# A cross-attention block on 8 cores: earlier context parts, an earlier diagonal, merged token and column loads, and softmax sums from rounded parts

## The edit

- The context parts are taken earlier: with the new `CT_AT` the part of tiles 2 and 3 is split ahead of the first scores, not the second, and the last three parts one or two tiles earlier.
- `diagonal(0)`, which puts the maxima of half 0 on a diagonal, stands ahead of `context_r_low(5)` and no longer behind it.
- The six bias and mix columns come in the rows of the tokens, in one DMA instead of two.
- The sums over partitions no longer take `acc` in full precision. ScalarE rounds it, VectorE subtracts, and two single-pass matmuls with ones take the two parts. The parts lie where `c_b` and `top` were.
- The first query projection has its variance matmul behind one of its four input tiles, not two. `absorbed` waits for both query tiles of a half first and goes through the output tiles in its outer loop.

```diff
@@ -56,7 +56,7 @@
 
 CT_LOADS = ((0, 1), (1, 2), (2, 4), (4, 8), (8, 12), (12, 16))
 CT_PARTS = ((0, 1), (1, 2), (2, 4), (4, 6), (6, 8), (8, 10), (10, 12), (12, 14), (14, 16))
-CT_AT = (0, 1, 2, 4, 6, 8, 10, 12)
+CT_AT = (0, 0, 2, 4, 6, 7, 8, 10)
 LATE_QUERIES = 3
 LATE_ABSORBED = 5
 CR_LOADS = ((0, 4), (4, 8), (8, 12), (12, 16))
...
@@ -99,25 +99,34 @@
         qp_hi = place("qp_hi", [P, KT, HALVES * HC], F32R)
         qp_lo = place("qp_lo", [P, KT, HALVES * HC], F32R)
         qp_end = at[0]
-        x_t = place("x_t", [P, KT, TQ])
-        colt = place("colt", [P, 6, KT])
+        x_cols = place("x_cols", [P, KT * TQ + 6 * KT])
+        x_t = x_cols[:, 0:KT * TQ].rearrange("p (m t) -> p m t", m=KT)
+        colt = x_cols[:, KT * TQ:KT * TQ + 6 * KT].rearrange("p (n m) -> p n m", n=6)
         q_at = at[0]
         q_blk = place("q_blk", [P, KT, HPT, TQ])
         bk_at = at[0]
         bk_rep = place("bk_rep", [P, KT, P])
         at[0] = bk_at + 4 * 2 * HC
+        c_b_at = at[0]
         c_b = place("c_b", [P, HALVES, HC])
         shift = place("shift", [P, HALVES, HC])
+        top_at = at[0]
         top = place("top", [P, 2, HC])
         dg = place("dg", [P, 3, TRC])
         mx = place("mx", [P, 4])
-        ones = place("ones", [P, P])
+        ones_r = place("ones_r", [P, P], F32R)
+        ones = ones_r.bitcast(F32)
         avg = place("avg", [P, P])
         eps = place("eps", [P, 1])
         warm = place("warm", [P, 1])
         mix = place("mix", [P, 2, KT, 2])
         const = place("const", [P, 3 + HPT, P])
         assert at[0] <= nc.sbuf_top, (at[0], nc.sbuf_top)
+
+        acc_parts = []
+        for h, home in enumerate((c_b_at, top_at)):
+            at[0] = home
+            acc_parts.append(place(f"acc_parts{h}", [P, 2, HC], F32R))
 
         at[0] = ct_lo_at
         ct_raw = place("ct_raw", [P, NKT, KT, P])
...
@@ -255,7 +264,7 @@
 
         @block.sync
         def _(sp):
-            sp.dma_start(x_t[:, :, :], x).then_inc(S["in_x"], 16)
+            sp.dma_start(x_cols[:, :], x).then_inc(S["in_x"], 16)
             def query_weights(m):
                 sp.dma_start(wq_sb[:, m, :, :], wq[m]).then_inc(in_wq[m], 16)
 
...
@@ -365,10 +374,10 @@
                 pe.wait_ge(in_wkt[h], 16)
                 if h:
                     pe.wait_ge(S["qp_lo_set"], 2)
-                for i in range(MPH):
-                    m = h * MPH + i
-                    pe.wait_ge(S["q_set"], m + 1)
-                    for kt in range(KT):
+                pe.wait_ge(S["q_set"], (h + 1) * MPH)
+                for kt in range(KT):
+                    for i in range(MPH):
+                        m = h * MPH + i
                         last = pe.matmul(ps[:, 4 + kt, i * GC:(i + 1) * GC], wkt_sb[:, m, kt * P:kt * P + P],
                                          q_blk[:, m, :, :].rearrange("p j t -> p (j t)"), start=True, stop=True)
                         if i == MPH - 1 and kt % 2:
...
@@ -443,11 +452,13 @@
 
             def sums(h):
 
-                pe.wait_ge(S["acc_set"], h + 1)
                 if h == 0:
                     pe.wait_ge(S["u_act"], 1)
                     pe.wait_ge(S["u_dve"], 1)
-                pe.matmul(ps[:, (5, 7)[h], 0:HC], ones[:, :], acc[h][:, 0, :], start=True, stop=True).then_inc(S["sum_mm"], 1)
+                pe.wait_ge(S["acc_lo_set"], h + 1)
+                o = ps[:, (5, 7)[h], 0:HC]
+                pe.matmul(o, ones_r[:, :], acc_parts[h][:, 0, :], start=True, stop=False)
+                pe.matmul(o, ones_r[:, :], acc_parts[h][:, 1, :], start=False, stop=True).then_inc(S["sum_mm"], 1)
 
             def head_outputs(h):
 
...
@@ -533,9 +544,9 @@
             warm_up(WARM_UPS // 2)
             pe.wait_ge(S["cen_set"], 1)
             pe.wait_ge(S["zero_set"], 1)
-            queries(0, range(KT // 2))
+            queries(0, range(1))
             variances(0, 2)
-            queries(0, range(KT // 2, KT))
+            queries(0, range(1, KT))
             for m in range(1, MPH):
                 queries(m)
             warm_up(WARM_UPS // 3)
...
@@ -708,6 +719,10 @@
                     act.wait_ge(S["pv_mm"], g - SLOTS + 1)
                 act.activation(p_hi[:, g % SLOTS, :, :], sc[:, h, 2 * pair:2 * pair + 2, :], ACT.Copy).then_inc(S["p_hi_set"], 1)
 
+            def sum_high(h):
+                act.wait_ge(S["acc_set"], h + 1)
+                act.activation(acc_parts[h][:, 0, :], acc[h][:, 0, :], ACT.Copy).then_inc(S["acc_hi_set"], 1)
+
             def weight_part(name, part, half):
 
                 if part == 0:
...
@@ -717,7 +732,6 @@
                 o = slice(half * KT // 2, (half + 1) * KT // 2)
                 act.activation(w_parts[name][:, part, o, :], w_sb[name][:, o, :], ACT.Copy).then_inc(part_set[name], 1)
 
-            act.dma_start(colt[:, :, :], cols).then_inc(S["in_cols"], 16)
             act.wait_ge(S["eps_set"], 1)
             load_table(ACT.Sqrt)
             deviation(0)
...
@@ -726,8 +740,9 @@
             absorbed_high(0, 0)
             absorbed_high(0, 1)
             for t in range(NKT):
-                if t in CT_AT:
-                    context_t_high(CT_AT.index(t) + 1)
+                for i in range(len(CT_AT)):
+                    if CT_AT[i] == t:
+                        context_t_high(i + 1)
                 scores(0, t)
                 if t == LATE_ABSORBED:
                     absorbed_high(1, 0)
...
@@ -753,6 +768,8 @@
             probabilities(1, 1)
             high_parts(1, 1)
             for pair in range(2, PAIRS, 2):
+                if pair == 4:
+                    sum_high(0)
                 probabilities(1, pair)
                 probabilities(1, pair + 1)
                 high_parts(1, pair // 2 + 1)
...
@@ -761,6 +778,7 @@
             high_parts(1, SLOTS - 1)
             act.wait_ge(S["pv_mm"], PAIRS)
             act.activation(u_sb[:, 0, 0:2, :], ps[:, 4:6, 0:HC], ACT.Copy).then_inc(S["u_act"], 1)
+            sum_high(1)
             for pair in range(SLOTS, PAIRS):
                 high_parts(1, pair)
             for half in range(2):
...
@@ -940,6 +958,11 @@
                 if pair == PAIRS - 1:
                     dve.tensor_tensor(acc[h][:, 0, :], acc[h][:, 0, :], acc[h][:, 1, :], ALU.add).then_inc(S["acc_set"], 1)
 
+            def sum_low(h):
+                dve.wait_ge(S["acc_hi_set"], h + 1)
+                dve.tensor_tensor(acc_parts[h][:, 1, :], acc[h][:, 0, :], acc_parts[h][:, 0, :].bitcast(F32),
+                                  ALU.subtract).then_inc(S["acc_lo_set"], 1)
+
             def softmax_sums(h):
                 dve.wait_ge(S["sum_mm"], h + 1)
                 link(dve.reciprocal(rs[:, h, :], ps[:, (5, 7)[h], 0:HC]))
...
@@ -974,8 +996,9 @@
             absorbed_low(0, 0)
             absorbed_low(0, 1)
             for t in range(NKT):
-                if t in CT_AT:
-                    context_t_low(CT_AT.index(t) + 1)
+                for i in range(len(CT_AT)):
+                    if CT_AT[i] == t:
+                        context_t_low(i + 1)
                 if t == LATE_QUERIES:
                     for m in range(MPH, KT):
                         query_columns(m)
...
@@ -988,8 +1011,8 @@
                     context_r_low(CR_FIRST.index(t))
 
             context_r_low(4)
+            diagonal(0)
             context_r_low(5)
-            diagonal(0)
             context_r_low(6)
             running_maximum(1, 0)
             running_maximum(1, 1)
...
@@ -1042,6 +1065,7 @@
             low_parts(1, 2)
             less_maximum(1, 6)
             less_maximum(1, 7)
+            sum_low(0)
             for pair in range(3, SLOTS):
                 running_sum(1, pair)
                 if pair == SLOTS - 1:
...
@@ -1050,6 +1074,7 @@
             running_sum(1, PAIRS - 1)
             dve.wait_ge(S["pv_mm"], PAIRS)
             dve.tensor_copy(u_sb[:, 0, 2:4, :], ps[:, 6:8, 0:HC]).then_inc(S["u_dve"], 1)
+            sum_low(1)
             for half in range(2):
                 weight_rest("w_q", half)
             low_parts(1, SLOTS)
...
@@ -1265,7 +1290,7 @@
             pool.memset(avg[:, :], 1.0 / D).then_inc(S["avg_set"], 1)
             pool.memset(cen0[:, :, TQ:TP], 0.0).then_inc(S["zero_set"], 1)
             pool.memset(ones[:, :], 1.0).then_inc(S["ones_set"], 1)
-            pool.wait_ge(S["in_cols"], 16)
+            pool.wait_ge(S["in_x"], 16)
             pool.wait_ge(S["ones_set"], 1)
             pool.tensor_tensor(bk_rep[:, :, :], over(colt[:, BK, :], P), tiles_over(ones[:, :], KT), ALU.mult).then_inc(S["bk_set"], 1)
             for i, mu in enumerate((MU_K, MU_R)):
...
@@ -1354,7 +1379,7 @@
         b, i = divmod(c, CPB)
         ctx_b = a["ctx_1024"][b]
         tokens = a["x"][b, starts[i]:starts[i] + TQ]
-        m = {"x": tokens.T.reshape(KT, P, TQ).transpose(1, 0, 2), **shared,
+        m = {"x": np.concatenate([tokens.T.reshape(KT, P, TQ).transpose(1, 0, 2).reshape(P, KT * TQ), cols], 1), **shared,
```

(11 more changed lines are left out.)

## The computation

```
x: (2, 128, 512)   ctx: (2, 2048, 512)   16 heads of width 32, all float32
x = x + softmax((LN(x) Wq + bq)(ctx Wk + bk)^T / sqrt(32)) (ctx Wv + bv) Wo + bo
x = x + attn(LN(x))      # per token, heads against heads: softmax(Q) (softmax(K^T) V)
x = x + ffn(LN(x))       # sigmoid(xr W_r) * (relu(xk W_k)^2 W_v), xk and xr mix each token with the one before
```

## The kernel as it stood

| what | value |
|---|---|
| time, median of 3 runs (lowest, highest) | 153.76 us (153.4, 154.01) |
| the profiled execution's own time | 153.86 us |
| its span (slowest of 8 cores; the others 150.8 to 151.6 us) | 152.1 us |
| PE (TensorE matmuls) busy | 143.0 us, 94% |
| PEld (TensorE weight loads) busy | 138.4 us, 91% |
| DVE (VectorE) busy | 118.0 us, 78% |
| ACT (ScalarE) busy | 81.2 us, 53% |
| POOL (GpSimd) busy | 12.4 us, 8% |
| the chain that ended last | PE 76%, DVE 10%, DMA 5%, ACT 4%, issue 2% |

### One profiled run, no edit

One profiled execution on the slowest core, in us unless ns is written; L12 is line 12 of the kernel. 1 busy time (PEld: TensorE's weight loads), 2 busy tenths in 40 slices (PEclk: granted clock), 3 DMA queues, 4 the chain that ended last, 5 costly groups with the idle time before them and its releaser, 6 DMA issues.

```text
span 152.1 us, 3100 instructions; the slowest of 8 cores (150.8 to 152.1 us)
## 1 busy us (share of the span) xinstructions
PE 143.0 (94%) x1276; PEld 138.4 (91%) x1276; DVE 118.0 (78%) x220; ACT 81.2 (53%) x139; POOL 12.4 (8%) x33
## 2 busy tenths in 40 slices
PE   7979899998999999999999999999999899988990
PEld 7978899998998999999999999999999799855990
DVE  0446483879699999797499989999889669759882
ACT  3256445776687478731775692625662424655400
POOL 4100000000000000030000020247000100300000
PEclk9999999999999999999999999999999999999999
DMA  7799999996000000029999500351716000000000
GB/s 99 216 341 310 335 340 345 332 360 231 2 2 4 0 0 0 4 73 291 260 314 304 211 0 4 101 175 28 252 34 241 0 6 0 4 0 0 0 4 18
DMA packets 4333, 19.93 MB, mean 131 GB/s; under 512 B 864, under 2 KB 992, under 8 KB 2400
## 3 DMA queue, kind: packets, MB, share of 16 engines
q1 hardware_dynamic: 4176, 19.73, 41.7%
q10 hardware_dynamic: 144, 0.01, 0.1%
HBM read 19.68 MB, written 0.07 MB: 130 GB/s over the span
## 4 chain that ended last, share of the span: by engine, by line
PE 76%; DVE 10%; DMA 5%; ACT 4%; issue 2%; SPq 1%; DVEq 0%
PE ps L440 10%; PE ps L434 10%; PE ps L435 10%; PE ps L400 9%; PE ps L404 9%; PE ps L396 8%; DMA wkt_sb<-in_wkt 5%; PE ps L324 4%; PE ps L372 3%; PE ps L476 3%; PE ps L513 2%; DVE cr_lo L897 2%; DVE ct_lo L891 2%; PE ps L348 1%; ACT cr_hi L685 1%
## 5 line engine op out<-in xcount | busy, mean ns | idle before, releaser
L434 PE MATMUL ps<-p_hi,cr_hi 128*128 128x264 f32 x120 | 30.9, 289 | 0.0
L435 PE MATMUL ps<-p_hi,cr_lo 128*128 128x264 f32 x120 | 30.4, 284 | 0.0
L435 PEld LDWEIGHTS ps<-p_hi,cr_lo 128*128 128x128 f32 x120 | 22.7, 189 | 0.0
L434 PEld LDWEIGHTS ps<-p_hi,cr_hi 128*128 128x128 f32 x120 | 22.6, 188 | 0.0
L400 PE MATMUL ps<-qp_hi,ct_lo 128*128 128x264 f32 x128 | 21.1, 287 | 0.9 <-DVE ct_lo L891 0.9
L396 PE MATMUL ps<-qp_hi,ct_hi 128*128 128x264 f32 x128 | 21.7, 290 | 0.1
L404 PE MATMUL ps<-qp_lo,ct_hi 128*128 128x264 f32 x128 | 20.7, 284 | 0.0
L696 ACT ACTIVATE sc<-ps 128x264 f32<-128x264 f32 x32 | 12.5, 390 | 15.0 <-PE ps L404 14.4
L440 PE MATMUL ps<-p_lo,cr_hi 128*128 128x264 f32 x120 | 19.5, 285 | 0.0
L400 PEld LDWEIGHTS ps<-qp_hi,ct_lo 128*128 128x128 f32 x128 | 17.6, 188 | 1.4 <-DVE ct_lo L891 1.4
L396 PEld LDWEIGHTS ps<-qp_hi,ct_hi 128*128 128x128 f32 x128 | 17.7, 188 | 0.6 <-issue 0.2
(11 more groups left out here) (203 smaller groups left out, 235.4 us busy)
## 6 DMA issues: line engine op xcount, KB each, us to landing
cr_raw<-in_ctx_r SPq DMA_DIRECT2D x4, 1024.0 KB, 24.2
ct_raw<-in_ctx_t SPq DMA_DIRECT2D x3, 1024.0 KB, 14.8
wq_sb<-in_wq SPq DMA_DIRECT2D x4, 256.0 KB, 6.7
wkt_sb<-in_wkt SPq DMA_DIRECT2D x2, 512.0 KB, 10.0
w_q_sb<-in_w_q SPq DMA_DIRECT2D x1, 1024.0 KB, 6.1
w_k_sb<-in_w_k SPq DMA_DIRECT2D x1, 1024.0 KB, 9.8
wv_sb<-in_wv SPq DMA_DIRECT2D x1, 1024.0 KB, 12.9
wo_sb<-in_wo SPq DMA_DIRECT2D x1, 1024.0 KB, 16.1
```

Of the source, the lines that this page charges most:

```text
L434: pe.matmul(o, cr_hi[:, t, d], hi, start=t == 0, stop=False)
L435: pe.matmul(o, cr_lo[:, t, d], hi, start=False, stop=False)
```

## On the chip

The kernel now needs 1.6% less time.

The changed kernel takes 151.5 us (median of 4 runs, 151.41 to 151.73), the kernel before 153.88 us in its runs on the same chip. The ratio is 0.9839, with a 95% interval of 0.9817 to 0.986: 2.4 us, or 1.6%, faster. The range of the forecast, 151.4 to 153.2 us, holds the time, close to its lower end. Some executions are slower as a whole, with a lower granted TensorE clock on one die (one of the kernel before took 168.22 us, with 0.82 to 0.90 granted on four cores); all times and ratios here leave them out.

The account below looks back on a forecast made before the run. The prediction took TensorE, busy almost without a break, to bound the kernel where the change acts. Holes 1.74 plus sums 0.40 less VectorE 0.4 gave 1.7 us, so 153.8 becomes 152.1 us, between 151.4 and 153.2.

Parts of the forecast that it names:

- holes of TensorE that close: First score matmuls to first maxima: four TensorE gaps, from late context parts and the first diagonal, would close, saving 1.74 us.
- shorter sum matmuls: Sums over partitions: four single-pass matmuls would take 0.49 us instead of 0.89 us in full precision, saving 0.40 us.
- 0.4 us lost again on VectorE: Near the second half's first output scaling: two new subtractions of about 0.43 us each on dense VectorE would lose 0.4 us.
- The merged load and the new orders gain nothing that I count: Start of the kernel: merged load of tokens and columns, reordered query and absorbed matmuls were counted as no gain.
- The third part may not have landed: First scores: ScalarE would reach the early third context part before its data, delaying scores and leaving holes open; slower: chance 0.05.
- the other side: Slower outcome: late third context part keeps holes open, VectorE's 0.86 us come wholly on the end: 154.4 us; slower: chance 0.05.

## Afterwards

### Why the prediction was right, and where its terms were off

The forecast was 152.1 us, from holes of TensorE that close (1.74 us), shorter sum matmuls (0.40 us) and 0.4 us lost again on VectorE. Measured: 151.5 us, 2.4 us faster than before. The main mechanism was right; the holes were sized too small, and the 0.4 us taken off had the right size by luck, as it was lost in another way.

**The main cause, that closing holes in TensorE's stream ahead of 48 us makes the kernel faster, was right.** Taking the context parts one or two tiles earlier, and the diagonal ahead of one more row rest, closed them. With the old places of the context parts and of the diagonal put back, and all the rest of the change kept, the gain was gone: ratio 1.0001 (0.9964 to 1.0038). With these places alone in the kernel before the ratio was 0.9845 (0.9808 to 0.9881), and that of the full change is 0.9839. A matmul late in an otherwise unbroken stream moves all that follows: from the spread of the maxima to the sums both kernels take 51 us, so that what was won ahead of it arrives.

**The size of the holes was read too small.** The forecast added up idle brackets: 0.24, 0.66, 0.49 and 0.35 us, 1.74 us in all. The three stretches that hold them, from the first score to the matmul that spreads the first maxima, became 0.87, 0.84 and 0.49 us shorter, 2.20 us. The reason can be read from the timeline of TensorE before:

```profile
33.82 0.65 PE L404 MATMUL ps<-qp_lo,ct_hi 128*128 128x264 f32 x4
34.30 0.67 PE L396 MATMUL ps<-qp_hi,ct_hi 128*128 128x264 f32 x4
...
36.06 0.66 PE L404 MATMUL ps<-qp_lo,ct_hi 128*128 128x264 f32 x4
```

A group of four lasts 0.65 us by its row, but the next starts 0.48 us after it. The group between the second and the third of these rows, which waited for a context rest, starts at 35.46 us with a bracket of 0.49 us. The bracket counts from the modelled end, so it leaves out the overlap of 0.19 us: from 34.30 to 35.46 us are 1.16 us, less 0.48 for the group itself 0.68 us, not 0.49. The Trainium skill says in "Perfetto Trace Analysis", section "Summary: the profiler window per engine type", that the end of a TensorE instruction in a profile is estimated; the trace agrees, with single matmuls of this width that last 0.28 us and follow each other in 0.12 us. By starts the holes at 16, 35 and 48 us cost 0.69, 0.68 and 0.51 us, and with 0.22 us at the third tile's start 2.1 us. The first two brackets, 0.24 and 0.66 us, were rows of the weight loads and came out nearly right; the two of matmul rows were short by 0.19 and 0.16 us. Starts also show what no bracket did: a context rest 0.10 us late at 38.5 us, and after a hole 0.60 us to the next group instead of 0.48 (35.46 to 36.06 us).

**The sums: 0.40 us forecast, 0.38 us measured**, from the start of the sums to the last weighted pair, 16.61 to 16.23 us on the mean of the cores, which is the same within the reading of 0.02 us.

**The loss on VectorE was mostly somewhere else.** The forecast took 0.4 us off because two subtractions of 0.43 us enter a dense stretch of VectorE. They did delay VectorE: on the mean of the cores its first scaling of the second half starts 1.40 us after the first matmul of the last weighted pair, where it started after 1.02 us. But TensorE had room for most of that. The last scaling ends only 0.07 us later by the same count, and all of TensorE behind it comes 0.07 us later, too little for a wait of its own to be marked. With full-precision sums and without the new operations, the time from the sums to the keys of the second block was 25.06 us, beside 25.12 us in the changed kernel, and 24.74 us in the changed kernel with the two idle fills that take the stall of the next paragraph out of it. An operation without idle time before it is not yet one that somebody waits for; the reader's own wait has to be looked at.

**A loss of nearly the same size came from something that the forecast did not have.** The add that makes the centred input of the second block started 0.37 us too late, with its matmul done, and the keys' projection behind it. Neither timing nor the subtractions' work is the cause, but the place of that add in VectorE's instruction stream: two tiny fills at the start of the kernel before, which put the add where the change puts it, made its wait grow from 0.67 to 1.04 us on all 8 cores (ratio 1.0022, 0.9999 to 1.0045); the same two fills in the changed kernel brought it back to 0.67 us, and the time from the sums to the keys from 25.12 to 24.74 us. The change adds just two instructions to VectorE ahead of that add. So the new sums gave 0.38 us, and the two instructions that they need took 0.37 us back by their number and some 0.07 us by their work.

**"The merged load and the new orders gain nothing that I count" was nearly right.** The start of the absorbed matmuls came at 8.68 to 8.96 us on the mean of the cores in five kernels with the merged load, and at 8.70 to 9.22 us in three with two loads, so that nothing is seen. The new order of the absorbed matmuls took 0.15 us off the stretch to the first score (2.40 us with the old order put back, 2.25 us with the new one), but the first tile of scores then took 1.82 us instead of 1.73, so that some 0.06 us was left; no time showed it. The other 0.1 us of the 2.52 us that the kernel before took there is not laid to the order, as two more kernels with the old order took 2.41 us.

**"The third part may not have landed" happened, on some cores, and cost less than the holes that closed.** In the changed kernel on core 0, the slowest, ScalarE took the second and the third part in one run at 11.60 us, with no wait for memory, and the first scores at 13.28 us. Then it waited for the fourth part, 2.14 us up to 17.26 us:

```profile
11.60 1.57 ACT L692 ACTIVATE ct_hi<-ct_raw 128x512 fp32r<-128x512 f32 x2
...
17.26 1.06 ACT L692 ACTIVATE ct_hi<-ct_raw 128x1024 fp32r<-128x1024 f32 x1 [2.14 <-DMA ct_raw<-in_ctx_t]
```

On core 1 of the same run it waited for the third part, and TensorE's third tile was held up:

```profile
12.52 1.06 ACT L692 ACTIVATE ct_hi<-ct_raw 128x1024 fp32r<-128x1024 f32 x1 [0.56 <-DMA ct_raw<-in_ctx_t]
```

```profile
14.25 0.65 PE L405 MATMUL ps<-qp_hi,ct_hi 128*128 128x264 f32 x4
14.89 0.75 PE L409 MATMUL ps<-qp_hi,ct_lo 128*128 128x264 f32 x4
```

That tile took 1.71 us there, 1.45 to 1.46 us on the seven other cores, and 2.24 to 2.26 us in the kernel before. In the four other kernels that have the parts early it took over 1.5 us on 10 of 32 cores, at most 2.07 us, with ScalarE waiting up to 0.97 us for the part. So this way to a slower kernel was real, but it gave back only part of what the holes had cost. The late fourth part held TensorE up a little as well, 0.25 us on core 6. The forecast's price for the other side, 154.4 us, does not come out of its own terms either: 153.8 less 0.40 for the sums plus 0.86 are 154.3 us.

The sum, by stretches on the mean of the cores: 2.20 us of holes, 0.38 us of sums, 0.27 us to the first score, 0.08 us between, less 0.42 us (0.37 of it the stall) and less 0.19 us of a later start, is 2.3 us at the keys of the second block, where the kernel's time fell by 2.4 us. What stays open is the 0.1 us to 0.3 us by which single stretches at the start and behind the keys differ from run to run.

### What to carry to other kernels

Where one engine runs without a break, price each hole by the spacing of the groups around it, not by the idle bracket, and look for the cause in the queue of the engine that releases it: here moving a few operations ahead of others that nobody awaited gave some 2.2 us and cost no work. An operation that is moved ahead can meet data that has not landed, and the slowest core's trace need not show it: look at all cores. Before taking off a price for new work on a second engine, look whether the first one ever waits there, and by how much its last reader comes later. And after an edit that changes how many instructions an engine has, compare its waits in the latency-bound part one by one: one that grew although its releaser did not come later may be a stall that hangs on the place in the stream, and two idle fills can test that.

### What was not expected of the hardware

- A fixed stall of 0.37 us ahead of one instruction of VectorE, on all cores alike, that comes and goes with two instructions more or less ahead of it. With 0 and with 4 instructions more than the kernel before it is not seen (0.67 us of wait), with 2 more it is (1.04 us), on each of the 8 cores of eight kernels. A fetch of instructions on queue 14 moved from about 121 us to about 114 us with the last two, so it belongs to this stream. The Trainium skill says in "Runtime: NRT & Kernel Launch", section "Instruction fetch mechanics", that a sequencer fetches the next page of instructions while it executes the present one, and that crossing a page is mostly hidden; no run here shows that the 0.37 us is such a crossing. Nor is the fetch shown to be the cause: in the changed kernel it starts about 0.65 us after the late add, and in the kernel before, which has no stall, a fetch starts 1.1 to 1.3 us after the same add. Why the stall needs just this place stays open.
- One and the same GpSimd product of 256 columns took either 1.0 us or 3.28 us, and nothing between. Where it was short, the first of VectorE's two rests beside it took 1.64 us, where it was long 1.22 us. In the kernel before it was short on 6 cores and long on 2, in the changed kernel long on all 8. Everywhere the product started 0.45 us ahead of the rests, so the order of the two does not decide it; what does is not shown. Nobody waited for either: the time from the sums to the keys of the second block is the same on all cores of the kernel before, within 0.02 us.
